# Two biases loaded ahead of the context, and the self-attention query parts moved to GpSimd's queue

### What does this kernel compute?

```
x = _layernorm(x + attn(x, causal))                    # 16 heads, softmax(q k / sqrt(8) + mask) v
x = _layernorm(x + xattn(x, ctx_1024, mask))           # 6404 keys
x = _layernorm(x + moe(x))                             # top 2 of 8 experts, and a shared one
```

### What was edited?

The biases of the self-attention queries and keys (`b_q1`, `b_k1`, 0.5 KB each) are loaded first on ScalarE's queue instead of third and fourth on SyncE's, and ScalarE waits for them before it issues the context's four loads. `queries_sp` for self-attention, three stores of the query parts, the store of the shift and sixteen loads, is issued by GpSimd after its memsets, not by SyncE between the keys of the first and of the second pair. The semaphores of the general path get common names for its two runs, with counts that go on from the first to the second; that path is not run here.

```diff
@@ general path
-                    pe.wait_ge(sem(n + "_qhead"), it + 1)
+                    pe.wait_ge(sem("g_qhead"), past(n, ITS) + it + 1)
...
@@ queries_sp_self
             load_keys(sp, SELF, 0)
-            queries_sp(sp, "self")
...
@@ SyncE
             ld(w["q1"][:, :], A["w_q1"], "ld_q1")
-            for n in ("q1", "k1"):
-                ld(bcol[n][:, :], A["b_" + n], "ld_bcol")
             ld(w["v1"][:, :], A["w_v1"], "ld_v1")
...
@@ GpSimd
                 pool.memset(vx[pl.name][:, :, :, HD:VW], 1.0).then_inc(sem("v_ones"), 1)
+            queries_sp(pool, "self")
...
@@ ScalarE
             ld = lambda dst, src, s: act.dma_start(dst, src).then_inc(sem(s), 16)
+            for n in ("q1", "k1"):
+                ld(bcol[n][:, :], A["b_" + n], "ld_bcol")
             ld(w["k1"][:, :], A["w_k1"], "ld_k1")
+            act.wait_ge(sem("ld_bcol"), 32)
             for i in range(0, len(CH), LOADED):
                 c, m = CH[i][0], sum(m for _, m in CH[i:i + LOADED])
                 ld(ctxT[:, c:c + m], A["ctxT"][:, c:c + m], f"ld_ctx{i // LOADED}")
 
-            act.wait_ge(sem("ld_bcol"), 32)
             act.wait_ge(sem("self_kv_projected"), 1)
```

More of the change, by code:

```diff
@@ L505, in key_chunks, with past @@
             return [(c, min(BANK, keys_of[n] - c)) for c in range(0, keys_of[n], BANK)]
+        ITS, CHS, GRS = QT * H, len(key_chunks("gself")), len(range(0, SELF.tiles, 4))
+        def past(n, in_self):
+            return in_self if n == "gcross" else 0
         def key_groups(pl):
@@ L514, in general_pe @@
                     it = qt * H + h
-                    pe.wait_ge(sem(n + "_qhead"), it + 1)
+                    pe.wait_ge(sem("g_qhead"), past(n, ITS) + it + 1)
                     for c, (k0, m) in enumerate(chunks):
                         if c >= 4:
-                            pe.wait_ge(sem(n + "_masked"), it * len(chunks) + c - 3)
+                            pe.wait_ge(sem("g_masked"), past(n, ITS * CHS) + it * len(chunks) + c - 3)
                         pe.matmul(ps[:, c % 4, 0:m], qhead[:, :], kT[:, k0:k0 + m], start=True, stop=True)\
-                            .then_inc(sem(n + "_scored"), 1)
-                    pe.wait_ge(sem(n + "_exped"), it + 1)
+                            .then_inc(sem("g_scored"), 1)
+                    pe.wait_ge(sem("g_exped"), past(n, ITS) + it + 1)
                     def turn(i):
                         if i >= 2:
-                            pe.wait_ge(sem(n + "_probT"), it * len(groups) + i - 1)
+                            pe.wait_ge(sem("g_probT"), past(n, ITS * GRS) + it * len(groups) + i - 1)
                         for j, kt in enumerate(groups[i]):
                             last = pe.transpose(ps[:, 4 + i % 2, j * P:(j + 1) * P], srow[:, kt * P:(kt + 1) * P], ident[:, :])
-                        last.then_inc(sem(n + "_turned_p"), 1)
+                        last.then_inc(sem("g_turned_p"), 1)
                     turn(0)
@@ L533, in general_pe @@
                             turn(i + 1)
-                        pe.wait_ge(sem(n + "_probT"), it * len(groups) + i + 1)
+                        pe.wait_ge(sem("g_probT"), past(n, ITS * GRS) + it * len(groups) + i + 1)
                         for j, kt in enumerate(kts):
@@ L538, in general_pe @@
                                              start=kt == 0, stop=kt == pl.tiles - 1)
-                        last.then_inc(sem(n + "_summed"), 1)
-                pe.wait_ge(sem(n + "_headed"), qt * (H + 1) + H)
-                pe.transpose(ps[:, 7, 0:P], orow[:, :], ident[:, :]).then_inc(sem(n + "_turned_o"), 1)
+                        last.then_inc(sem("g_summed"), 1)
+                pe.wait_ge(sem("g_headed"), past(n, QT * (H + 1)) + qt * (H + 1) + H)
+                pe.transpose(ps[:, 7, 0:P], orow[:, :], ident[:, :]).then_inc(sem("g_turned_o"), 1)
         def general_act(act, n, pl):
@@ L547, in general_act @@
                     it = qt * H + h
-                    act.wait_ge(sem(n + "_maxed"), it + 1)
+                    act.wait_ge(sem("g_maxed"), past(n, ITS) + it + 1)
                     act.activation(srow[:, 0:keys_of[n]], srow[:, 0:keys_of[n]], ACT.Exp, bias=stat[:, 1:2],
-                                   accum_out=stat[:, 2:3]).then_inc(sem(n + "_exped"), 1)
+                                   accum_out=stat[:, 2:3]).then_inc(sem("g_exped"), 1)
                     for i, kts in enumerate(groups):
-                        act.wait_ge(sem(n + "_turned_p"), it * len(groups) + i + 1)
+                        act.wait_ge(sem("g_turned_p"), past(n, ITS * GRS) + it * len(groups) + i + 1)
                         if i >= 2:
-                            act.wait_ge(sem(n + "_summed"), it * len(groups) + i - 1)
+                            act.wait_ge(sem("g_summed"), past(n, ITS * GRS) + it * len(groups) + i - 1)
                         act.activation(probT[:, i % 2, 0:len(kts) * P], ps[:, 4 + i % 2, 0:len(kts) * P], ACT.Copy)\
-                            .then_inc(sem(n + "_probT"), 1)
+                            .then_inc(sem("g_probT"), 1)
         def general_dve(dve, n, pl, q, factor):
@@ L563, in general_dve @@
                     dve.tensor_scalar(qhead[:, :], q[:, bass.ds(qt * P, P)], hblk[:, bass.ds(h, 1)], None, ALU.mult)\
-                        .then_inc(sem(n + "_qhead"), 1)
-                    dve.wait_ge(sem(n + "_mask_in"), (qt + 1) * 32)
+                        .then_inc(sem("g_qhead"), 1)
+                    dve.wait_ge(sem("g_mask_in"), past(n, QT * 32) + (qt + 1) * 32)
                     for c, (k0, m) in enumerate(chunks):
                         mask = mrow[0][:, k0:k0 + m] if k0 < MR else mrow[1][:, k0 - MR:k0 - MR + m]
-                        dve.wait_ge(sem(n + "_scored"), it * len(chunks) + c + 1)
+                        dve.wait_ge(sem("g_scored"), past(n, ITS * CHS) + it * len(chunks) + c + 1)
@@ L569, in general_dve @@
                         dve.scalar_tensor_tensor(out=srow[:, k0:k0 + m], in0=mask, scalar=factor, in1=ps[:, c % 4, 0:m],
[L570 to L578, removed]
+                                                 op0=ALU.mult, op1=ALU.add).then_inc(sem("g_masked"), 1)
+                    dve.wait_ge(sem("g_masked"), past(n, ITS * CHS) + (it + 1) * len(chunks))
+                    dve.tensor_reduce(stat[:, 0:1], srow[:, 0:keys_of[n]], AX.X, ALU.max).then_inc(sem("g_stat"), 1)
@@ new lines, in general_dve @@
+                    dve.wait_ge(sem("g_stat"), past(n, 2 * ITS) + 2 * it + 1)
+                    dve.tensor_scalar(stat[:, 1:2], stat[:, 0:1], -1.0, None, ALU.mult).then_inc(sem("g_maxed"), 1)
+                    dve.wait_ge(sem("g_exped"), past(n, ITS) + it + 1)
+                    dve.reciprocal(stat[:, 3:4], stat[:, 2:3]).then_inc(sem("g_stat"), 1)
+                    dve.wait_ge(sem("g_stat"), past(n, 2 * ITS) + 2 * it + 2)
+                    dve.wait_ge(sem("g_summed"), past(n, ITS * GRS) + (it + 1) * len(groups))
@@ L579, in general_dve @@
                     dve.tensor_scalar(orow[:, bass.ds(h * HD, HD)], ps[:, 6, 0:HD], stat[:, 3:4], None, ALU.mult)\
[L580 to L583, removed]
+                        .then_inc(sem("g_headed"), 1)
+                dve.wait_ge(sem("g_turned_o"), past(n, QT) + qt + 1)
@@ L585, in general_sp @@
+                dve.tensor_copy(heads_g[:, bass.ds(qt * P, P)], ps[:, 7, 0:P]).then_inc(sem("g_headed"), 1)
+            dve.wait_ge(sem("g_headed"), past(n, QT * (H + 1)) + QT * (H + 1))
         def general_sp(sp, n, mask):
@@ L592, in load @@
                 second = mrow[1][:, 0:wide - cut] if wide > MR else mrow[0][:, cut:wide]
-                sp.dma_start(mrow[0][:, 0:cut], rows[:, 0:cut]).then_inc(sem(n + "_mask_in"), 16)
-                sp.dma_start(second, rows[:, cut:wide]).then_inc(sem(n + "_mask_in"), 16)
+                sp.dma_start(mrow[0][:, 0:cut], rows[:, 0:cut]).then_inc(sem("g_mask_in"), 16)
+                sp.dma_start(second, rows[:, cut:wide]).then_inc(sem("g_mask_in"), 16)
             load(0)
             with sp.Fori(1, QT) as qt:
-                sp.wait_ge(sem(n + "_masked"), qt * H * len(key_chunks(n)))
+                sp.wait_ge(sem("g_masked"), past(n, ITS * CHS) + qt * H * len(key_chunks(n)))
                 load(qt)
@@ L668, in _ @@
                 general_sp(sp, "gself", A["c_causal"])
-                sp.wait_ge(sem("gself_masked"), QT * H * len(key_chunks("gself")))
+                sp.wait_ge(sem("g_masked"), ITS * CHS)
                 general_sp(sp, "gcross", A["mask"])
```

### What does the profiler show before the change?

How to read it: one execution, slowest core, us unless ns; L and a number is a source line. 1 busy time by engine, 2 the same in 40 slices (tenths; PEclk the granted TensorE clock), 3 DMA queues, 4 the chain that set the end, 5 groups by cost and what they waited for, 6 DMA issues and landing times.

```text
span 1046.7 us, 14963 instructions
## 1 busy us (share of the span) xinstructions
PE 919.3 (88%) x6022; PEld 223.8 (21%) x6022; DVE 302.6 (29%) x450; ACT 860.6 (82%) x954; POOL 63.8 (6%) x108
## 2 busy tenths in 40 slices
PE   5889964999999999999999999999999999966996
PEld 2522221111111111111111111111111111114442
DVE  5646467041240032014003201400230050036455
ACT  3368723999999999999999999999999999941221
POOL 3012100010010000001000000100010010000000
PEclk9999975999999999999999999999999999977998
DMA  5743423732230042023003201410330041000900
GB/s 201 127 117 107 139 76 88 206 96 63 70 108 1 2 113 64 1 60 114 4 2 108 71 1 29 118 33 1 83 95 1 1 145 58 1 4 2 221 0 20
DMA packets 28268, 71.97 MB, mean 69 GB/s; under 512 B 9930, under 2 KB 13770, under 8 KB 26900
## 3 DMA queue, kind: packets, MB, share of 16 engines
q0 software_dynamic: 7872, 40.59, 13.1%
q1 hardware_dynamic: 15012, 25.99, 9.9%
q10 hardware_dynamic: 5312, 4.41, 1.4%
HBM read 58.41 MB, written 11.38 MB: 67 GB/s over the span
## 4 chain that ended last, share of the span: by engine, by line
ACT 52%; issue 19%; PE 17%; DVE 5%; DMA 4%; SPq 2%; DVEq 0%; ACTq 0%
ACT ring L258 52%; PE ps L230 5%; PE ps L809 4%; PE ps L214 3%; PE ps L820 2%; DVE dens L428 1%; DMA kst_self<-kscr_self 1%; PE ps L208 1%; DMA b_k<-in_b_k 1%; SPq L405 1%; SPq L278 1%; PE ps L446 1%; DVE xn L473 0%; PE ps L438 0%; DMA dens<-oev 0%
## 5 line engine op out<-in xcount | busy, mean ns | idle before, releaser
L258 ACT ACTIVATE ring<-ps 128x1024 f32<-128x1024 f32 x896 | 819.2, 1704 | 41.5 <-PE ps L214 41.4
L230 PE MATMUL ps<-ring,vx_cross 128*9 128x512 f32 x3264 | 428.1, 597 | 0.5 <-ACT ring L258 0.5
L214 PE MATMUL ps<-region_q,region_k 52*128 52x512 bf16 x1632 | 319.2, 389 | 65.5 <-DMA region_q<-sscr_cross 6.7
L214 PEld LDWEIGHTS ps<-region_q,region_k 52*128 52x128 bf16 x1632 | 78.2, 93 | 535.5 <-ACT ring L258 526.9
L267 DVE COPY oev<-ps 128x512 f32<-128x512 f32 x16 | 11.1, 692 | 511.1 <-PE ps L230 511.1
L1000 DVE TENSOR_TENSOR kst_self<-kst_self,region_m 128x801 f32<-128x801 f32 x32 | 31.8, 994 | 135.3 <-DMA kst_self<-in_mask 135.3
L230 PEld LDWEIGHTS ps<-ring,vx_cross 128*9 128x9 f32 x3264 | 48.6, 88 | 95.1 <-issue 92.0
L898 ACT ACTIVATE ring<-ps 128x512 f32<-128x512 f32 (+1 forms) x28 | 16.6, 597 | 52.9 <-PE ps L809 52.9
L809 PE MATMUL ps<-xT,region_m 128*128 128x512 f32 (+1 forms) x112 | 54.0, 607 | 1.3 <-DVE wT L1063 1.3
L230 PE MATMUL ps<-ring,vx_self 128*9 128x512 f32 (+3 forms) x384 | 55.0, 492 | 0.0
L722 POOL DMA_DIRECT2D kst_self<-in_mask x32 | 17.5, 548 | 570.6 <-DVE good L1002 570.6
(11 more groups left out here) (142 smaller groups left out, 345.6 us busy)
## 6 DMA issues: line engine op xcount, KB each, us to landing
kst_self<-in_mask POOLq DMA_DIRECT2D x32, 400.5 KB, 3.8
yn<-in_mask POOLq DMA_DIRECT2D x24, 400.5 KB, 6.4
kscr_cross<-region_k POOLq DMA_DIRECT2D x24, 204.0 KB, 3.4
region_k<-kscr_cross SPq DMA_DIRECT2D x16, 306.0 KB
kTscr<-region_m POOLq DMA_DIRECT2D x8, 408.0 KB, 4.6
region_k<-kscr_cross SPq DMA_DIRECT2D x16, 204.0 KB
region_m<-in_mask POOLq DMA_DIRECT2D x1, 3202.0 KB, 19.6
yn<-in_mask POOLq DMA_DIRECT2D x8, 398.5 KB, 3.6
```

What stands on the lines that cost most here:

```text
L214: last = pe.matmul(ps[:, 2 * (k % SLOTS) + a, at:at + m], kst[n][rows, (p % 2) * pl.width + kt * P:(p % 2) * pl.width + (kt + 1) * P], qs[ ...
L230: last = pe.matmul(ps[row:row + VW, 6 + p % 2, q0 - x * BANK:BANK], vx[n][:, 2 * p + a, kt, :], ring[:, (p * pl.n + s) % RING, a * BANK + ...
L258: act.activation(ring[:, k % RING, :].rearrange("p (a n) -> p a n", a=2)[:, :, 0:m], banks, ACT.Exp)\
```

### How long did it take before?

| | |
|---|---|
| median of 3 | 1046.71 us (1046.02 to 1047.84) |
| profiled execution | 1048.46 us, span 1046.7 us |
| TensorE / ScalarE / VectorE / GpSimd busy | 919.3 / 860.6 / 302.6 / 63.8 us |
| DMA, 0 to 60 us | 9.03 MB, mean 151 GB/s |
| GpSimd's DMA issue at L709 | 24, mean 544 ns |
| SyncE's issues at L278 from 43.62 us | the keys of pairs 2 and 3 of self-attention |

### Faster or slower?

About level: a run takes 0.32% more time than it did.

| | |
|---|---|
| before, median of 9 | 1046.48 us (1045.36 to 1047.84) |
| changed, median of 9 | 1050.23 us (1047.84 to 1051.59) |
| ratio | 1.0032, 95% interval 1.0020 to 1.0043 |
| profiled execution | 1049.28 us, span 1047.5 us |
| GpSimd busy | 74.8 us (63.8 before) |

The kernel became 3.75 us slower. The forecast was 8 us faster.

What follows compares the result with a forecast made beforehand. The prediction took TensorE as the bound where the change acts, held twice by transfers. Gains of 4 us (first score), 3.15 (key wait) and 1.5 (clock) made 8.7 us, less a little: 1038.5 us, range 1036 to 1042.

Steps and rivals of the forecast that it cites:

- only move forward: After the first score: self stage is TensorE's own work, cross-attention ScalarE's; both only start sooner, with no added time.
- 4 us were forecast: Start to first score: TensorE's own work and VectorE's chain gate it, both about 4 us sooner; gain 4 us.
- 14 to 15 forecast: Kernel start: TensorE begins the context's keys at 14 to 15 us instead of 17.88, once the context's weights are there.
- the 0.54 us each that was assumed: GpSimd's sixteen query loads: 0.54 us per issue, ending near 35 us, before the scores start near 44.
- 8.7 us had been forecast: Whole kernel: gains of 4 + 3.15 + 1.5 us, less a little for a new small wait.
- The 3.15 us wait for the second pair's keys: Second pair's start: SyncE issues its keys near 30 us, not from 43.62, so TensorE's 3.15 us wait goes.
- 1.5 us of slow clock: After the second pair's key wait: granted clock 0.85 instead of 1.00 for 10 us; this loss of about 1.5 us goes.
- The prediction's rival: First or second pair: GpSimd's loads slow or late, TensorE waits, second clock loss; about 1049 us; slower given 0.03.

### Why was the prediction wrong?

The prediction was 1038.5 us, 8 us faster; measured were 1050.23 us against 1046.48 us, 3.75 us slower.

**The main cause.** The change gave the self-attention query loads to GpSimd's queue and so issued them from 24.03 us on instead of 35.50 us, ahead of ScalarE's own late loads (from 28.56 us). ScalarE's queue, with 2048 four-byte elements of one small table (`hsel`) on it, then drained so slowly that ScalarE stayed 17.15 us in the issue of its last load, `tri8` (3.44 us before), and began its first exponential at 51.44 us, though TensorE's first scores were there from 43.55 us on. TensorE waited 7.66 us for it and ran at a granted clock of 0.50 until 56 us. Two runs show it, each taking away one of the two ingredients. With GpSimd's second group of loads held until the late loads had landed, the issue took 3.48 us and the kernel 1044.03 us. With `hsel` read in rows and nothing else touched, the issue took 2.17 us and the kernel 1040.83 us, 9.4 us less. Moving the query loads alone, with the biases left on SyncE's queue, took 1054.03 us; moving the biases alone took 1043.47 us.

**The step that failed.** The prediction took everything after the first score as TensorE's own work that would "only move forward". It asked of GpSimd's loads only whether they would be issued in time and land in time, and never what they would do to ScalarE's queue; a late start of ScalarE stood in its sum at nothing. The runs showed 7.66 us of wait for ScalarE in its place, and about 1 us more of slow clock: the self-attention stage, from the first score to the first reciprocal behind it, took 100.62 us where it takes 92.0 us without them. The sign was there in the trace of before: ScalarE's issue of `tri8` took 3.44 us where most of its other late issues took about 0.45 us, and `tri8` landed 17.3 us after its issue. A queue with a long backlog stood on an engine that has to compute next.

**What it had right.** The first score comes 4.53 us earlier than in the first profile of before and 3.68 us earlier than in the second, where 4 us were forecast. TensorE starts the context's keys at 13.80 us (14 to 15 forecast). GpSimd's sixteen query loads are all issued by 32.8 us, near the 0.54 us each that was assumed, and the second pair's keys were no longer waited for.

**A sum that came out by luck.** With the stall taken away by the layout of `hsel`, self-attention ended 9.14 us earlier than in the first profile of before (144.64 - 135.50), and 8.7 us had been forecast. That does not bear the sum out, for part of this gain needs no change of queue. The kernel before with `hsel` in rows had neither the wait for the second pair's keys nor the slow clock, and its self-attention ended at 139.21 us. Against that the change is worth 3.71 us (139.21 - 135.50), nearly all of it at the first score (47.21 - 43.53).

**A term read from one execution.** The 3.15 us wait for the second pair's keys was counted as if every execution had it. A second profile of the unchanged kernel has no such wait, and its span is 2.7 us shorter (1044.0 against 1046.7). So even without the stall the gain over the median of before would have been less than 8.7 us. With `hsel` in rows the changed kernel took 1040.83 us, 5.5 us below the 1046.37 us measured beside it, and the layout alone gave 2.1 us in the old order.

**The clock.** The prediction gave back 1.5 us of slow clock with the key wait. A second profile of the kernel before had the slow clock (granted 0.72 from 48 to 54 us) without that wait. The changed kernel had it too: 0.50 from 48 to 56 us, within and behind its long idle time. It was away only in the two kernels with `hsel` in rows, whose stage of 92.0 us had no long wait in it. What it costs can be read from the second profile of before: 93.37 - 92.0 = 1.4 us. Why it fell there, and in the run with GpSimd's second group held back (0.60 from 46 to 50 us), with no wait of over 1 us ahead of it is not settled.

**The other side that was named.** The prediction's rival was that GpSimd's loads are slow themselves and TensorE waits for them, about 1049 us. The time was near that, but by luck: GpSimd's loads were in time, and their neighbour was not.

The Trainium skill, page "DMA: Bandwidth & Descriptors", says under "Queues, rings and completion order" that each DMA engine takes turns between the queues it has work for, a packet at a time, where a packet is a bundle of descriptors, typically some 9 to 17. From 28 to 52 us of the changed kernel GpSimd's and ScalarE's queues each had close to half of the engines' time (43.7% and 50.7%), with 1.43 MB in 716 packets and 0.89 MB in 4253 as the trace counts them. That is six to one, so a turn was not one packet of the trace's count on each side, and the trace neither confirms nor refutes the turns. The same page of the Trainium skill says under "Rules for kernel authors" that a non-contiguous last dimension comes down to "one descriptor per element". The trace agrees: with the 2048 elements of `hsel` read as 16 rows, ScalarE's late loads had 2032 packets fewer (4400 against 2368).

What remains an inference is that the issue waits for room on ScalarE's own queue. The two long issues, 17.15 and 16.02 us, began with 4150 and 3841 packets of that queue not yet started, and those of 3.69 us and less with 2768 or fewer. But when the issue ended, between 238 and 1681 were left, so how much room there is, and whether it is counted so, is not shown. Nor is it shown whether the same loads would do the same harm from SyncE's queue if they were issued as early.

### What carries over to other kernels?

Before moving loads to another queue, look at who else has loads under way in that stretch, and whether one of them is an engine that must compute next. An issue that takes several us where its neighbours take 0.4 us (3.44 us here before the change) is a sign of a long backlog on that queue; on ScalarE it turned into a late start of 7.66 us once the backlog grew. Load small tables in rows: here 8 KB in four-byte elements cost 9.4 us. Issuing them from an engine with nothing else to do should keep a computing engine free as well, but no run tried it.

### What was not expected of the hardware?

- One issue of a 32 KB load held ScalarE for 17.15, 16.02, 3.44, 2.17 or 0.45 us, with 4150, 3841, 2718, 2124 or 725 packets of its own queue not yet started when it began.
- How late a load lands and how long it holds its issuer are different things: `tri8` landed 17.5 us after its issue while that issue took 2.17 us, and in the kernel before 17.3 us after an issue of 3.44 us.
- From one execution to the next of the same kernel, a wait of 3.15 us came and went, and with it 3.19 us of the self-attention stage (96.56 - 93.37). One profile of before was not enough to price it.
